# A two-layer graph-attention kernel: one product ahead of a transpose, a reordered start of the second network on VectorE, and a self-loop written in one pass

### What does this kernel compute?

```python
def _L1_gnn_ref(x, edge_index, W1, ...):
    h0 = x
    h = gat_conv(x, edge_index, W1, a_src1, a_dst1, b1, HEADS, HID, True)   # 4 heads of 256, xl = x @ W1
    h = layer_norm(h, g1, be1)
    h = jax.nn.relu(h)
    h = h + (h0 @ Wr1 + br1)
    h1 = h
    h = gat_conv(h, edge_index, W2, a_src2, a_dst2, b2, 1, OUT_DIM, False)
    h = layer_norm(h, g2, be2)
    return h + (h1 @ Wr2 + br2)

edge_index = jnp.stack([src, dst])
x = _layernorm(x + _L0_gnn_ref(x, src, dst, L0_gnn_W, L0_gnn_attn_l, L0_gnn_attn_r, L0_gnn_W_res), axis=-1)
x = _layernorm(x + _L1_gnn_ref(x, edge_index, L1_gnn_W1, ...), axis=-1)
```

### What does the change do?

On TensorE the last aggregation is halved around the transpose of the first x1 tile, and the first product stands ahead of turn_agg0. ScalarE splits W1's second block first and copies the aggregate before its third split. VectorE does the scaling of tile 1 before the normalisation of tile 0, its additions before the low parts of tile 0, and takes the low part of tile 1 ahead of the additions of tile 2. The self-loop is one maximum with a matrix that is zero on the diagonal and very low elsewhere, two products earlier; GpSimd holds its bias additions from the 17th on until these loops are written.

```diff
@@ -16,6 +16,7 @@
 P = 128
 BANK = 512
 NO_EDGE_FACTOR = 1.0e29
+FAR_BELOW = -1.0e38
 MIN_CEILING = 1.0e29
 MAX_FLOOR = -1.0e29
 SLOPE = 0.2
@@ -72,7 +73,7 @@
             return ctx.enter_context(nc.semaphore(name))
 
         ident = sbuf("ident", [P])
-        off_diag = sbuf("off_diag", [P])
+        loop_only = sbuf("loop_only", [P])
         att = sbuf("att", [NT, 2 * H0])
         diag_count = sbuf("diag_count", [NT])
         diag_ln = sbuf("diag_ln", [NT])
@@ -423,7 +424,7 @@
         split_order1 = [2, 1, 0] + list(range(WBUFS1, BLOCKS1))
         split_after1 = {28: 3, 31: 4, 35: 5, 48: 6, 55: 7}
         rest_after1 = {45: 5, 51: 6, 58: 7}
-        DOTS1_EARLY, LC1_FROM = 24, 52
+        DOTS1_EARLY, LC1_FROM, B1_HELD = 24, 50, 16
         dots_after1 = {p: 1 + p % 2 for p in range(XLS1, XLS1 + 11)}
         assert DOTS1_EARLY + sum(dots_after1.values()) >= XLS1
 
@@ -438,7 +439,7 @@
 
         def emptied1(p):
             if p < 4:
-                return S.agg_kept, UNITS0
+                return (S.kept0, ROWS0) if p < 2 else (S.agg0, UNITS0) if p == 2 else (S.agg_kept, UNITS0)
             return (S.xl1, p - 3) if p - 4 < XLS1 else (S.res1, p - 3 - XLS1)
 
         def gemm_bank1(p):
@@ -606,7 +607,7 @@
                 store_res1(p)
                 if p >= BLOCKS1 * NT - 2 * NT and p % 2:
                     i = (p - (BLOCKS1 * NT - 2 * NT)) // 2
-                    e.wait_ge(S.lc1, 2 * (i + 1))
+                    e.wait_ge(S.lc1, i + 1)
                     e.dma_start(lc_dram[row_slice(i), :], LC[0:rows[i], i, :]).then_inc(S.lc_out, 16)
             e.wait_ge(S.gemm1, BLOCKS1 * NT)
             load_row1(1)
@@ -955,11 +956,13 @@
                 last.then_inc(S.turned1, 1)
 
             e.wait_ge(S.kept0, ROWS0)
+            use0(UNITS0 - 1, range(HT))
             turn_x1(0)
-            use0(UNITS0 - 1, range(NT))
-            turn_agg0(UNITS0 - 1)
+            use0(UNITS0 - 1, range(HT, NT))
             for p, step in enumerate(order1):
                 gemm1(p)
+                if p == 0:
+                    turn_agg0(UNITS0 - 1)
                 if step in turn_after1:
                     turn_x1(turn_after1[step])
                 if step == (H1 + 1, 7):
@@ -1336,10 +1339,10 @@
                 e.activation(y, y, ACT.Identity, bias=shift2[0:m, r % 2:r % 2 + 1],
                              scale=rstd[0:m, r:r + 1]).then_inc(S.y, 1)
 
+            split_w1(1)
             keep_x1(0)
-            split_w1(1)
+            keep_agg0(UNITS0 - 1)
             split_w1(0)
-            keep_agg0(UNITS0 - 1)
             keep_turned0(UNITS0 - 1)
             for p, step in enumerate(order1):
                 if p < XLS1:
@@ -1570,7 +1573,7 @@
             def halves_of(ap):
                 return [ap[:, 0:D // 2], ap[:, D // 2:D]]
 
-            def first_sum(i):
+            def first_scaled(i):
                 m = rows[i]
                 tile = acc0[0:m, i, :]
                 r = recip0[0:m, i % 2, :]
@@ -1582,6 +1585,10 @@
                 by_head = tile.rearrange("p (h c) -> p h c", h=H0)
                 e.tensor_tensor(by_head, by_head, r.unsqueeze(2).to_broadcast([m, H0, C0]),
                                 ALU.mult).then_inc(S.normed0, 1)
+
+            def first_added(i):
+                m = rows[i]
+                tile = acc0[0:m, i, :]
                 t = 2 * i
                 e.wait_ge(S.normed0, i + 1)
                 e.wait_ge(*x0_loaded(t))
@@ -1712,23 +1719,29 @@
                 e.wait_ge(S.h_conv, NT * (H1 - 1) + i + 1)
                 norm_stats(NT + i, i, [xl1[0:rows[i], i, k, :] for k in range(H1)])
 
-            first_sum(0)
+            first_scaled(0)
+            first_added(0)
             first_stats(0)
+            first_scaled(1)
             first_norm(0)
+            first_added(1)
             rest_w1(2)
             rest_x1(0)
-            for i in range(1, NT):
-                first_sum(i)
-                if i == 1:
-                    rest_w1(1)
-                if 1 < i < 4:
+            first_stats(1)
+            rest_w1(1)
+            first_norm(1)
+            rest_w1(0)
+            for i in range(2, NT):
+                first_scaled(i)
+                if i == 2:
+                    rest_x1(1)
+                first_added(i)
+                if i == 3:
                     rest_x1(i - 1)
                 first_stats(i)
                 if i >= 4:
                     rest_x1(i - 1)
                 first_norm(i)
-                if i == 1:
-                    rest_w1(0)
             rest_x1(NT - 1)
             rest_w1(WBUFS1)
             for p in range(DOTS1_EARLY):
@@ -1742,10 +1755,8 @@
                 block_ = LC[0:m, i, i * P:i * P + m]
                 if i == 0:
                     e.wait_ge(S.diag_ln, 1)
-                e.tensor_tensor(block_, block_, off_diag[0:m, 0:m], ALU.mult).then_inc(S.lc1, 1)
-                e.wait_ge(S.lc1, 2 * i + 1)
-                e.scalar_tensor_tensor(out=block_, in0=ident[0:m, 0:m], scalar=diag_ln[0:m, i:i + 1], in1=block_,
-                                       op0=ALU.mult, op1=ALU.add).then_inc(S.lc1, 1)
+                e.scalar_tensor_tensor(out=block_, in0=loop_only[0:m, 0:m], scalar=diag_ln[0:m, i:i + 1], in1=block_,
+                                       op0=ALU.add, op1=ALU.max).then_inc(S.lc1, 1)
 
             def rest_exp1(r):
                 w = rows[r % NT]
@@ -1771,7 +1782,7 @@
                     one_more_edge(p - LC1_FROM)
                 if step == (BLOCKS1 - 1, 5):
                     e.wait_ge(S.terms1, 1)
-                    e.wait_ge(S.lc1, 2 * NT)
+                    e.wait_ge(S.lc1, NT)
                     leaky1(0)
                     least1(0)
                 if step == (BLOCKS1 - 1, 7):
@@ -1985,12 +1996,12 @@
             e.memset(zero, 0.0).then_inc(S.const, 1)
             e.iota(iota_i, [[1, N]], base=0, channel_multiplier=0).then_inc(S.const, 1)
             e.memset(ident[:, :], 0.0).then_inc(S.const, 1)
-            e.memset(off_diag[:, :], 1.0).then_inc(S.const, 1)
+            e.memset(loop_only[:, :], FAR_BELOW).then_inc(S.const, 1)
             e.memset(zeros, 0.0).then_inc(S.const, 1)
             e.wait_ge(S.const, 5)
             e.affine_select(out=ident[:, :], in_=ident[:, :], compare_op=ALU.not_equal, fill=1.0, base=0,
                             pattern=[[-1, P]], channel_multiplier=1).then_inc(S.const, 1)
-            e.affine_select(out=off_diag[:, :], in_=off_diag[:, :], compare_op=ALU.not_equal, fill=0.0, base=0,
+            e.affine_select(out=loop_only[:, :], in_=loop_only[:, :], compare_op=ALU.not_equal, fill=0.0, base=0,
                             pattern=[[-1, P]], channel_multiplier=1).then_inc(S.const, 1)
             e.memset(minus_half[:, :], -0.5).then_inc(S.const, 1)
             e.memset(att[:, :, :], 0.0).then_inc(S.const, 1)
@@ -2022,6 +2033,8 @@
             e.wait_ge(S.vecs1_in, 16)
             e.wait_ge(S.dots1, 2 * XLS1)
             for p in range(XLS1):
+                if p == B1_HELD:
+                    e.wait_ge(S.lc1, NT)
                 add_b1(p)
 
             for h in range(1, H1):
```

### What does the profiler show before the change?

How to read it: one execution, slowest core, us unless ns; L and a number is a source line. 1 busy time by engine, 2 the same in 40 slices (tenths; PEclk the granted TensorE clock), 3 DMA queues, 4 the chain that set the end, 5 groups by cost and what they waited for, 6 DMA issues and landing times.

```text
span 1148.9 us, 20069 instructions
## 1 busy us (share of the span) xinstructions
PE 1061.3 (92%) x7857; PEld 909.5 (79%) x7857; DVE 974.4 (85%) x1539; ACT 646.4 (56%) x1061; POOL 145.9 (13%) x154
## 2 busy tenths in 40 slices
PE   5997698989889898899999999999999999999996
PEld 3775466666656665799999999999998888888884
DVE  7998999999999999894884899999987874397874
ACT  7557699989999999322210467676722312234331
POOL 1000000000000000000056021120310133421111
PEclk9998899999999999999999999999999999999998
DMA  4114020202020203544046510203041124343211
GB/s 145 51 75 150 1 91 1 91 1 90 1 91 1 96 1 98 178 155 144 16 137 220 192 46 1 83 1 132 17 183 56 42 93 169 128 144 137 75 62 51
DMA packets 39860, 98.95 MB, mean 86 GB/s; under 512 B 4467, under 2 KB 17147, under 8 KB 39765
## 3 DMA queue, kind: packets, MB, share of 16 engines
q1 hardware_dynamic: 39766, 97.66, 24.7%
HBM read 70.74 MB, written 26.90 MB: 85 GB/s over the span
## 4 chain that ended last, share of the span: by engine, by line
PE 60%; DVE 27%; issue 10%; DMA 1%; ACT 1%; POOL 0%; DVEq 0%; SPq 0%; POOLq 0%
PE psum L1027 14%; DVE R L1555 14%; PE psum L938 13%; PE psum L988 12%; PE psum L1056 9%; DVE R L1541 7%; PE psum L953 4%; PE psum L717 3%; PE psum L821 2%; PE psum L1004 1%; DVE LC L1524 1%; PE psum L1039 1%; PE psum L809 1%; DVE stats L1563 1%; DMA rowbuf<-rows_spill 0%
## 5 line engine op out<-in xcount | busy, mean ns | idle before, releaser
L880 PE MATMUL psum<-ident,R 128*128 128x128 f32 (+3 forms) x1200 | 159.5, 282 | 48.7 <-ACT R L1175 48.5
L880 PEld LDWEIGHTS psum<-ident,R 128*128 128x128 f32 (+3 forms) x1200 | 129.7, 143 | 89.8 <-ACT R L1175 82.0
L1555 DVE CUSTOM_DVE_ANT_0 R<-R,LC 128x1250 f32<-128x1250 f32 x120 | 173.1, 1443 | 0.0
L1175 ACT ACTIVATE R<-R,row_max 128x1250 f32<-128x1250 f32 x120 | 161.3, 1344 | 12.6 <-DVE row_max L1555 10.8
L894 PE MATMUL psum<-R 128*64 128x256 f32 (+3 forms) x1200 | 148.2, 386 | 0.0
L1191 ACT COPY R<-psum 128x1280 f32<-128x1280 f32 x120 | 143.2, 1194 | 1.5 <-PE psum L880 1.5
L938 PE MATMUL psum<-w_hi,x1T_hi 128*128 128x256 f32 (+1 forms) x480 | 136.4, 284 | 3.8 <-DVE x1T_lo L1635 1.6
L938 PE MATMUL psum<-w_lo,x1T_hi 128*128 128x256 f32 (+1 forms) x480 | 135.1, 282 | 0.0
L938 PE MATMUL psum<-w_hi,x1T_lo 128*128 128x256 f32 (+1 forms) x480 | 135.1, 281 | 0.0
L1541 DVE SCALAR_TENSOR_TENSOR R<-R 128x1250 f32<-128x1250 f32 x80 | 120.4, 1505 | 0.0
L2004 POOL TENSOR_TENSOR rstd<-rstd,minus_half 128x1 f32<-128x1 f32 (+1 forms) x40 | 32.5, 812 | 686.8 <-DVE rstd L1568 686.8
(11 more groups left out here) (220 smaller groups left out, 2533.8 us busy)
## 6 DMA issues: line engine op xcount, KB each, us to landing
R<-rows_spill SPq DMA_DIRECT2D x20, 625.0 KB, 5.5
rowbuf<-rows_spill SPq DMA_DIRECT2D x14, 625.0 KB, 5.2
lc_spill<-LC SPq DMA_DIRECT2D x9, 625.0 KB
LC<-lc_spill SPq DMA_DIRECT2D x9, 625.0 KB, 5.5
res_spill<-colbuf SPq DMA_DIRECT2D x36, 128.0 KB, 2.5
R<-res_spill SPq DMA_DIRECT2D x9, 512.0 KB, 4.0
R<-in_x_dram SPq DMA_DIRECT2D x1, 3456.0 KB
res_spill<-R SPq DMA_DIRECT2D x9, 384.0 KB
```

What stands on the lines that cost most here:

```text
L880: last = e.transpose(turn0[r % 2][0:m, s, 0:n_dst], ring[0:n_dst, r % RING0, s * P:s * P + m], ident[0:n_dst, 0:n_dst])
L1175: e.activation(ring[0:m, r % RING0, :], ring[0:m, r % RING0, :], ACT.Exp, bias=row_max[0:m, r % RING:r % RING + 1], scale=-1.0, accum_out= ...
L1555: e.tensor_tensor_reduce(slot, slot, LC[0:m, i, :], -1.0, MIN_CEILING, ALU.add, ALU.min, row_max[0:m, r % RING:r % RING + 1]).then_inc(S.l ...
```

### How fast was the old version?

| what | value |
|---|---|
| time, median of 3 | 1151.51 us (1150.78 to 1153.05) |
| profiled execution, own time | 1150.89 us |
| its span | 1148.9 us |
| TensorE busy | 1061.3 us, 92% of the span |
| VectorE busy | 974.4 us, 85% |
| ScalarE busy | 646.4 us, 56% |
| GpSimd busy | 145.9 us, 13% |

### Faster or slower?

New time over old: 0.9967, so close to no change.

| what | before | changed |
|---|---|---|
| time, median of 8 | 1152.03 us (1150.78 to 1155.0) | 1148.51 us (1147.45 to 1149.53) |
| profiled execution, own time | 1150.89 us | 1148.7 us |
| its span | 1148.9 us | 1146.7 us |

The ratio is 0.9967, 95% interval 0.9958 to 0.9976: 3.8 us faster (0.0033 of 1152.03), 2.8 to 4.8 us by the interval. The two profiled executions differ by only 2.2 us, since that of before was 1.1 us under its own median.

What follows compares the result with a forecast made beforehand. VectorE was taken to bound until about 491 us, then TensorE. Tile 1 normalised about 3.1 us earlier, less about 1.2 us at its store, moves the handover 2 us: 1149.5 us, range 1147.5 to 1151.5.

Steps and rivals of the forecast that it cites:

- VectorE's waits for the stores of x1: VectorE between the networks: largest hole, 2.41 us, waiting for tile 0's store before the low part; the change fills it.
- VectorE set the pace until it handed over to TensorE: Between the networks: VectorE paces until about 491 us, then TensorE's products; only an earlier handover counts.
- Tile 1 normalised 3.1 us earlier: VectorE between the networks: filled waits bring tile 1's normalisation to near 466.5 us instead of 469.61.
- 0.8 us of waiting for tile 0's store: VectorE, after tile 1's additions and a split of weights: some 0.8 us of the store wait remains.
- The wait of 0.67 us for tile 1's root: VectorE, before tile 1's normalisation: a hole of 0.67 us that the change fills.
- 1.2 us given back at tile 1's store: VectorE: tile 1's low part, now ahead of tile 2's additions, waits for its store; about 1.2 us at 4.33 us landing.
- Tile 2's transposes 2 us earlier, and the end by the same: TensorE: tile 2's transpose comes near 477 us instead of 478.91, and the handover moves by the same 2 us.
- worse case: Tile 1's store takes about 7 us, half clock on counting TensorE products costs 1.7 us: about 1154 us; slower 0.08.
- TensorE's first product sooner adds nothing: TensorE: first product ahead of the aggregation's transpose starts sooner, but TensorE then waits for tile 2 anyway; adds nothing.
- The shorter self-loop frees time where TensorE is busy: nothing: VectorE's self-loop: the shorter form frees VectorE time where TensorE is busy throughout; gain nothing.
- The bias additions end about 4 us later, and the attention rows have slack for it: GpSimd's held bias additions end about 4 us later; the attention rows' load has slack for that.

### Why was the prediction right in direction and too small?

The prediction put the gain at 2 us, 1149.5 us. Measured are 1148.51 us against 1152.03: 3.5 us by the medians, 3.8 us by the ratio 0.9967 (0.9958 to 0.9976). To a gain beyond 0.2% it gave a chance of 0.43; the whole interval lies beyond it.

**The main cause** is the transition between the networks, through VectorE's and TensorE's new orders together. From tile 0's scaling to the transposes of attention's terms the trace has 149.09 us before and 146.30 us changed; over all traces, the five with the old orders on TensorE and VectorE have 148.37 to 149.58 us (mean 149.0) and the four with both new orders 145.79 to 147.24 us (mean 146.3). Most of it is what the prediction named, VectorE's waits for the stores of x1: in the same traces they sum to 1.90 to 2.70 us (mean 2.40) with the old orders and to 0 to 1.51 us (mean 0.44) with the new ones, 2.0 of the 2.75 us. With both new orders but the old self-loop the kernel took 1148.38 us, ratio 0.9965 (0.9953 to 0.9978), the whole gain.

**What bounds.** Right: VectorE set the pace until it handed over to TensorE. In the changed kernel's trace that handover is at tile 2's transposes, at 475.52 us; from there to the transposes of the terms TensorE has one gap, the 1.55 us at 537.59 that the kernel before has as well. In two other traces with both new orders VectorE kept the pace until 489.2 and 489.3 us.

**Tile 1 normalised 3.1 us earlier.** The mechanism was right, the size was not. Counted from tile 0's scaling, the normalisation came 18.22 us later before (469.61 less 451.39) and 14.22 us later changed (466.23 less 452.01), 4.0 us. The prediction kept 0.8 us of waiting for tile 0's store, since that store had landed 4.33 us behind its issue; in the changed kernel it landed after 2.74 us, and there was no wait. The wait of 0.67 us for tile 1's root was to be filled as well, but 0.45 us of it stayed: the root took 2.00 us on GpSimd instead of 0.55, in each of the five traces in which it began just behind the start of VectorE's 1.75 us split of weights.

**1.2 us given back at tile 1's store.** This step failed. The low part of tile 1 did not wait in this trace, as its store landed after 2.31 us, nor in one other of the same order; in two more it waited 0.16 and 0.25 us. Both misses have one root: the landing of one store in one execution was taken as a fixed cost. The sum itself was sound, with 4.33 us the changed kernel would have waited 0.9 and 1.4 us. By the updates of their semaphores, fifteen of the sixteen parts of tile 0's store had landed 2.7 us behind the issue in the kernel before and the last after 4.33. The summary of that store's line in the same trace does not show this:

```profile
DMA to landing us min/median/max: 2.3/2.4/3.0
```

It counts only six of the ten issues, those with all their updates on record, and tile 0's is not among them. Over the eleven traces tile 0's store landed after 3.2 to 4.5 us in the six with TensorE's old order and after 2.7 to 3.0 us in the five with its new one. Tile 2's landed only after 4.5 to 4.7 us in four of them, of both orders, and VectorE waited 1.3 to 1.4 us for it. Why the last part is late, and why tile 0's store is sooner beside TensorE's new order, stays open.

**Tile 2's transposes 2 us earlier, and the end by the same.** They came 4.0 us earlier counted from the scaling (27.52 and 23.51 us), and 2.8 us reached the transposes of the terms. In this trace the other 1.2 us were lost on TensorE: its six transposes took 1.54 us instead of 0.87, and the 54 matmuls behind them 7.15 us instead of 6.30, as they ran for a while at half clock (granted 0.79 in 472 to 480 us). The prediction had named such a stretch as part of its worse case. Its price is smaller than it looks, as VectorE would have held TensorE up behind it: with twenty transposes in the gap ahead and no half clock the transition was 145.84 us, in another trace with the half clock 145.79. Whether TensorE's new gap of 2.36 us ahead of it brings the half clock stays open: filled it was gone, but it was gone in one execution with the gap as well. That the forecast gave back 1.2 us at a store and this trace lost 1.2 us on TensorE is chance.

**TensorE's first product sooner adds nothing.** Wrong for the change as a whole. Without TensorE's and ScalarE's new order the kernel took 1153.47 us, ratio 1.0008 (0.9997 to 1.0019): all was lost. The prediction looked at when TensorE is idle, not at who waits for its transpose. VectorE's new order takes the low part of tile 1 ahead of tile 2's additions, so it needs tile 1 turned by then, and it waited 2.62 us for it with the old TensorE order. That wait is visible in no row of the kernel before; it follows from the place to which the diff moves the consumer. The other way round, with VectorE's order put back the kernel took 1150.45 us, ratio 0.9976. Its transition of 147.50 us is 1.5 us under the mean of the old orders, and its one wait for a store, 0.83 us, is 1.6 us under theirs: there the whole gain of the transition is that tile 0's store landed sooner. An aggregate copied earlier on ScalarE alone, which let the first product start 2.7 us sooner, gave 0.9994 (0.9985 to 1.0004), so an early first product by itself shows no gain; what the new order is needed for is the transpose behind it.

**The shorter self-loop frees time where TensorE is busy: nothing.** Right for the trace that it was read from and beside the new orders: put back to two passes the kernel gave 0.9965. Not always so for the kernel before. Its second trace has the last loop's first pass at 6.06 us instead of 0.78, with GpSimd's bias additions running through it, and TensorE 1.33 us short in a stretch of 45.20 instead of 43.87 us; a variant of it has 6.62 us and the same loss. This occurs in two of three traces with the old orders and two passes beside GpSimd's additions, in neither of two with the new orders, and in none of the six with the additions held. The self-loop part alone, hold included, gave 0.9989 (0.9977 to 1.0001), so what it is worth by itself is not clear of nothing. That the 1.0 us between the traces' 2.8 and the 3.8 us by the ratio are such passes fits the numbers, but was not shown: the executions of before scatter over more than this, 1149.39 to 1154.98 us in 24, those of the changed kernel from 1147.45 to 1149.53 in 8.

**The bias additions end about 4 us later, and the attention rows have slack for it.** In the changed kernel they ended at 621.22 us, 0.7 us later than before; counted from the transposes of the terms, 22.9 instead of 20.0 us, 2.9 us later. TensorE has no gap there. VectorE waited 3.19 and 1.34 us for stores of products behind the late row load, but the second trace of the kernel before has such a wait too, 4.31 us. The slack is narrow, though. With the same hold on the kernel before, two passes and a start two products later, the additions ended at 628.5 us, TensorE lost 1.76 us and the kernel took 1154.35 us, ratio 1.0015 (1.0004 to 1.0026). Of the two, the shorter loops and the earlier start, no run shows which the hold needs.

### What carries over to other kernels?

When a diff moves a consumer forward in one engine's order, look up what its producer on the other engine is doing at the new moment; the trace of before shows no wait there, and either half of such a change, measured alone, can be worth little or nothing. Read the landing of a store in several traces before a sum is built on it: the piece that a chain names is one landing of one execution, and a summary over all issues may leave that very one out. And take a second trace of the kernel before when its profiled execution lies under its median: the time that it lacks may be spent in a place that the first one shows as quiet.

### What did the runs show of the hardware?

One VectorE pass with two inputs in SBUF, 98x98, took 6.06 and 6.62 us in two executions, beside a row of GpSimd additions with SBUF inputs at about 0.7 us each (14 in 9.74 us), and 0.40 to 0.78 us in three others with the same neighbours. The Trainium skill, in SBUF — State Buffer, section SBUF: two separate sides, says that a VectorE operation with two SBUF inputs and a GpSimd operation that reads SBUF need the same pair of ports, and that the one that starts first holds it for its whole instruction while the other blocks. The shorter costs agree: a pass over 128x128 and its second took 0.28 and 0.35 us with GpSimd held, and mostly 0.49 and 0.71 us with it running; and GpSimd's root of 128x1, 0.55 us elsewhere, took 2.00 us whenever it started 0.16 or 0.17 us behind VectorE's 1.75 us split of weights. Nine and ten of GpSimd's additions ended within the two long passes. If it was these ports that held them, the pair went back to GpSimd many times before VectorE got it; no run shows why.

The half clock of TensorE came in some executions and not in others of the same kernel, at about the same place: with both new orders and the old loops tile 2's six transposes took 0.88 us in one execution and 1.54 us in the next, behind gaps of 2.36 and 2.30 us. And 54 matmuls of a tile took 6.30 us in the kernel before and 6.38 in the changed one, at full clock in both, five tiles in a row (0.4 us in all). That too differs between executions: the changed kernel with the old loops has 6.38 us in one trace and 6.30 in the other. Its cause stays open.
